# Gated slot attention with a router: the order of logits, projections, softmax, ranks and choice is changed

**Profiler page.** One profiled execution on the slowest core, in us unless ns is written; L12 is line 12 of the kernel. 1 busy time (PEld: TensorE's weight loads), 2 busy tenths in 40 slices (PEclk: granted clock), 3 DMA queues, 4 the chain that ended last, 5 costly groups with the idle time before them and its releaser, 6 DMA issues.

```text
span 559.9 us, 12730 instructions
## 1 busy us (share of the span) xinstructions
PE 437.8 (78%) x3429; PEld 378.3 (68%) x3429; DVE 373.0 (67%) x1565; ACT 225.4 (40%) x624; POOL 182.5 (33%) x235
## 2 busy tenths in 40 slices
PE   0698999998989999841999994588898508999960
PEld 0376787877777878631999994366676408999950
DVE  4436757465757574734688884689887565888863
ACT  1536535343434353221677772011111005777730
POOL 4799020202020202022255453004423432455440
PEclk9879969596969696965899998555655557999995
DMA  7940000000000000002222222300000022222218
GB/s 152 312 103 2 1 20 2 20 1 21 1 20 1 20 2 20 1 21 71 56 71 66 69 68 64 116 0 30 29 21 20 33 64 54 68 75 66 71 38 225
DMA packets 41050, 29.31 MB, mean 52 GB/s; under 512 B 5936, under 2 KB 37456, under 8 KB 41008
## 3 DMA queue, kind: packets, MB, share of 16 engines
q1 hardware_dynamic: 30336, 16.66, 11.9%
q0 software_dynamic: 4544, 9.38, 4.7%
q10 hardware_dynamic: 6128, 2.76, 1.9%
HBM read 16.23 MB, written 12.55 MB: 51 GB/s over the span
## 4 chain that ended last, share of the span: by engine, by line
PE 62%; DVE 17%; issue 7%; ACT 6%; DMA 5%; POOL 1%; DVEq 0%; ACTq 0%; SPq 0%; POOLq 0%
PE banks L1456 13%; PE banks L1466 12%; PE banks L907 3%; PE banks L789 3%; PE banks L917 3%; PE banks L814 2%; PE banks L1641 2%; PE banks L1640 2%; PE banks L825 2%; PE banks L857 2%; DMA results<-expert_results 2%; PE banks L869 2%; PE banks L1639 2%; PE banks L1448 2%; PE banks L1656 2%
## 5 line engine op out<-in xcount | busy, mean ns | idle before, releaser
L635 POOL DMA_INDIRECT expert_inputs<-ro_rows,ro_slots x64 | 63.8, 996 | 251.6 <-DVE ro_slots L629 237.0
L1435 POOL DMA_INDIRECT expert_results<-ex_y,ex_to x78 | 75.8, 972 | 97.5 <-DVE ex_y L1512 87.2
L1456 PE MATMUL banks<-ex_x_t,ex_w_of_tile 128*128 128x128 f32 x624 | 86.3, 283 | 1.4 <-ACT ex_x_t L1543 1.4
L1466 PE MATMUL banks<-ex_w_of_tile,ex_h 128*128 128x128 f32 x624 | 83.0, 276 | 0.8 <-DVE ex_h L1493 0.8
L1456 PEld LDWEIGHTS banks<-ex_x_t,ex_w_of_tile 128*128 128x128 f32 x624 | 79.1, 199 | 2.8 <-ACT ex_x_t L1543 2.8
L1466 PEld LDWEIGHTS banks<-ex_w_of_tile,ex_h 128*128 128x128 f32 x624 | 76.2, 193 | 1.3 <-issue 1.2
L1547 ACT COPY ex_w_of_tile<-w 128x512 f32 x78 | 48.3, 619 | 15.6 <-DVE plan L684 15.6
L1493 DVE TENSOR_SCALAR ex_h<-banks,b 128x128 f32<-128x128 f32 x156 | 46.7, 340 | 7.9 <-PE banks L1456 7.9
L1555 ACT ACTIVATE ex_h<-banks,b 128x128 f32<-128x128 f32 x156 | 48.4, 361 | 2.3 <-PE banks L1456 2.3
L1543 ACT COPY ex_x_t<-banks 128x128 f32<-128x128 f32 x78 | 20.8, 266 | 52.9 <-PE banks L1448 52.9
L1448 PE MATMUL banks<-const,ex_x_in 128*128 128x128 f32 x78 | 22.1, 283 | 23.4 <-issue 12.4
(11 more groups left out here) (256 smaller groups left out, 928.9 us busy)
## 6 DMA issues: line engine op xcount, KB each, us to landing
ex_x_in<-expert_inputs SPq DMA_DIRECT2D x78, 65.0 KB
w<-in_L_ffn_W_dram SPq DMA_DIRECT2D x1, 2048.0 KB, 9.6
w<-in_L_ffn_W_dram SPq DMA_DIRECT2D x8, 256.0 KB, 7.2
results<-expert_results SPq DMA_DIRECT2D x6, 256.0 KB, 4.7
expert_results<-ex_y,ex_to POOLq DMA_INDIRECT x78
expert_inputs<-zero_rows SPq DMA_DIRECT2D x2, 520.0 KB, 9.2
expert_inputs<-ro_rows,ro_slots POOLq DMA_INDIRECT x64, 2.4
results<-expert_results SPq DMA_DIRECT2D x2, 512.0 KB, 6.4
```

Of the source, the lines that this page charges most:

```text
L635: self.nc.gpsimd.indirect_dma_start(rows_out[:, :], bass.IndirectOffsetOnAxis(ap=self.slots[n.par][:, 2 * u + k:2 * u + k + 1], axis=0), s ...
L1435: nc.gpsimd.indirect_dma_start(rows_out[:, :], bass.IndirectOffsetOnAxis(ap=to[j][:], axis=0), y[j][:], None).then_inc(stored[j], 16)
L1456: mm = pe.matmul(h_ps[j % 2][f // 2][:, P * (f % 2):P * (f % 2) + P], w1[j % GROUP][:, P * f:P * f + P], x_t[j % 2][:], start=True, stop=True)
L1466: mm = pe.matmul(y_ps[j % 2][:, 0:D], h[j % 2][:, f, :], w2[j][:, D * f:D * f + D], start=(f == 0), stop=(f == FB - 1))
```

**Timings so far.**

- time, median of 3 runs (lowest to highest): 562.36 us (561.62 to 564.59)
- the profiled execution: its time, its span: 561.75 us, 559.9 us
- PE, DVE, ACT, POOL busy: 437.8, 373.0, 225.4, 182.5 us (78%, 67%, 40%, 33% of the span)
- the chain that ended last, by engine: PE 62%, DVE 17%, issue 7%, ACT 6%, DMA 5%
- mean granted clock of TensorE: 0.787

**Computes.**

```python
def _gsa_recurrence(q, k, v, s, g, scale):
    def step(carry, inp):
        hk, hv = carry
        q_t, k_t, v_t, s_t, g_t = inp
        ge = jnp.exp(g_t)
        hk = hk * ge[:, :, None, :] + k_t[..., :, None] * s_t[..., None, :]
        logits = jnp.einsum('bhk,bhkm->bhm', q_t * scale, hk)
        p = jax.nn.softmax(logits, axis=-1)
        hv = hv * ge[..., :, None] + s_t[..., :, None] * v_t[..., None, :]
        o_t = jnp.einsum('bhm,bhmv->bhv', p, hv)
        return ((hk, hv), o_t)
...
q = _swish((x @ Wq).reshape(b, t, H, K))
k = _swish((x @ Wk).reshape(b, t, H, K))
v = (x @ Wv).reshape(b, t, H, V)
f = jax.nn.log_sigmoid((x @ Wf).reshape(b, t, H, M)) / GATE_LOGIT_NORMALIZER
s = 1.0 - jnp.exp(f)
o = _gsa_recurrence(q, k, v, s, f, scale=K ** (-0.5))
o = o * jax.lax.rsqrt(jnp.mean(o * o, axis=-1, keepdims=True) + NORM_EPS) * g_norm_w
return o.reshape(b, t, H * V) @ Wo
...
x = x + _L0_attn_a_ref(_layernorm(x, axis=-1), ...)
x = x + _L0_ffn_ref(_layernorm(x, axis=-1), ...)      # 8 experts, top 2 by the router
x = x + _L0_attn_b_ref(_layernorm(x, axis=-1), ...)   # state space
x = x + _L0_ffn_ref(_layernorm(x, axis=-1), ...)
```

**Patch.** On the PE the products of slots and pair come first among the logits, then those of the states; the projections of the next pair follow the logits; ranks move from ahead of the outputs to behind the attention matrix; the updates move ahead of the output's transpose; the unread products ahead of the weights' transposes go from 5 to 4, and 3 are new ahead of the weights by slots. DVE and ACT take the softmax of pair n ahead of the gates of pair n+1, and choice, margin and place later.

```diff
@@ -857,29 +857,27 @@
                     mm = pe.matmul(out, slot[n.par][:, u, M * h:M * h + M], kv[n.par][:, u, h], start=True, stop=True)
             mm.then_inc(s.u_ps, 1)
 
-        def raw_logits(n, u):
-            if u == 0:
-                wait(pe, s.sq, n.n)
-                wait(pe, s.on, n.n)
-                wait(pe, s.a_sb, n.n + 1)
+        def logits_of_pair(n):
+            for u in range(2):
+                for b in range(B):
+                    for h in range(H):
+                        rows, at = slice(64 * b, 64 * b + 64), 256 * u + M * h
+                        pe.matmul(e_ps[rows, at:at + M], a_sb[rows, u, h % 2, h // 2, :],
+                                  slot[n.par][rows, u, M * h:M * h + M], start=(u == 0 and h == 0), stop=False,
+                                  skip_group_check=True)
+
+        def logits_of_state(n, u):
             wait(pe, s.sk_sb, n.n * 2 + u + 1)
-
             for h in range(H):
                 at, e = 256 * u + M * h, h % 2
-                pe.matmul(e_ps[:, at:at + M], q_t[n.par][:, u, e, h // 2, :], sk_sb[u][:, M * e:M * e + M],
-                          start=(u == 0 and h == 0), stop=False, skip_group_check=True)
-            for b in range(B):
-                for h in range(H):
-                    rows, at = slice(64 * b, 64 * b + 64), 256 * u + M * h
-                    mm = pe.matmul(e_ps[rows, at:at + M], a_sb[rows, u, h % 2, h // 2, :],
-                                   slot[n.par][rows, u, M * h:M * h + M], start=False, stop=True,
-                                   skip_group_check=True)
+                mm = pe.matmul(e_ps[:, at:at + M], q_t[n.par][:, u, e, h // 2, :], sk_sb[u][:, M * e:M * e + M],
+                               start=False, stop=True, skip_group_check=True)
             if u == 1:
                 mm.then_inc(s.r_ps, 1)
 
         def weights_transposed(n):
             wait(pe, s.st_sb, n.n + 1)
-            keep_busy(pe, m, f_ps, 5)
+            keep_busy(pe, m, f_ps, 4)
             wait(pe, s.pw, n.n + 1)
             for u in range(2):
                 for p in range(2):
@@ -888,8 +886,9 @@
             mm.then_inc(s.pt_ps, 1)
 
         def weights_by_slots(n):
+            wait(pe, s.t1, n.n + 1)
+            keep_busy(pe, m, g_ps, 3)
             wait(pe, s.pt_sb, n.n + 1)
-            wait(pe, s.t1, n.n + 1)
             for u in range(2):
                 for p in range(2):
                     for b in range(B):
@@ -935,14 +934,18 @@
 
         def body(n):
 
+            wait(pe, s.sq, n.n)
+            wait(pe, s.on, n.n)
+            wait(pe, s.a_sb, n.n + 1)
             state_transposed(n, 0)
+            logits_of_pair(n)
+            logits_of_state(n, 0)
+            state_transposed(n, 1)
             if not is_last(n):
                 x_transposed(n.step(1))
-            raw_logits(n, 0)
-            state_transposed(n, 1)
+            logits_of_state(n, 1)
             if not is_last(n):
                 project(n.step(1))
-            raw_logits(n, 1)
             wait(pe, s.sk_sb, n.n * 2 + 2)
             if not is_first(n):
                 r.tensor_transposed(pe, n.step(-1))
@@ -951,22 +954,23 @@
             if not is_first(n):
                 r.tensor_logits(pe, n.step(-1))
             weights_transposed(n)
+            weights_by_slots(n)
             if not is_last(n):
                 gate_sums(n.step(1))
-            weights_by_slots(n)
+            outputs_of_states(n, parts[:-1])
+            outputs_of_pair(n)
+            if not is_last(n):
+                if not is_first(n):
+                    wait(pe, r.s.logits, n.n)
+                span_sums(n.step(1))
+                slots_transposed(n.step(1))
+                attend(n.step(1))
+                wait(pe, s.d_sb, n.n + 2)
             if not is_first(n):
                 r.tensor_ranks(pe, n.step(-1))
-            outputs_of_states(n, parts[:-1])
-            if not is_last(n):
-                wait(pe, r.s.moved, n.n)
-                span_sums(n.step(1))
-            outputs_of_pair(n)
-            if not is_last(n):
-                slots_transposed(n.step(1))
-                attend(n.step(1))
-            o_transposed(n)
             if not is_last(n):
                 updates(n.step(1))
+            o_transposed(n)
             project_out(n)
 
         pe.wait_ge(loads.const, 16)
@@ -1123,26 +1127,24 @@
                 residual(n.step(-1))
                 r.vector_norm(dve, n.step(-1), s.x1)
                 r.vector_normed(dve, n.step(-1))
+            softmax_in(n)
+            softmax_out(n)
             if not is_last(n):
                 gates_and_values(n.step(1))
-            softmax_in(n)
-            if not is_last(n):
+                cap_sigmoids(n.step(1))
                 softplus(n.step(1))
-                cap_sigmoids(n.step(1))
-            softmax_out(n)
+            mask_b(n)
             if not is_last(n):
                 gated(n.step(1))
+                slots(n.step(1))
             if not is_first(n):
                 r.vector_choose(dve, n.step(-1))
-            mask_b(n)
-            if not is_first(n):
-                r.vector_place(dve, n.step(-1))
-            if not is_last(n):
-                slots(n.step(1))
             out_norm_start(n)
             if not is_last(n):
                 carry_state(n)
             out_norm(n)
+            if not is_first(n):
+                r.vector_place(dve, n.step(-1))
 
         nc.vector.memset(st0[:], 0.0).then_inc(s.st0, 1)
         nc.vector.memset(r.before[:, 0, :], 0.0)
@@ -1262,30 +1264,29 @@
 
         def body(n):
             state_transposed(n, 0)
+            state_transposed(n, 1)
             if not is_last(n):
                 x_transposed(n.step(1))
-            state_transposed(n, 1)
             if not is_first(n):
                 r.scalar_norm(act, n.step(-1))
+            probabilities(n)
             if not is_last(n):
                 exps(n.step(1))
             if not is_first(n):
                 r.scalar_transposed(act, n.step(-1))
             if not is_last(n):
                 exps_transposed(n.step(1))
-                log1(n.step(1))
-            probabilities(n)
-            if not is_last(n):
-                sigmoids(n.step(1))
             weights_transposed(n)
             if not is_last(n):
+                log1(n.step(1))
+                sigmoids(n.step(1))
                 decays(n.step(1))
+                spread_q(n.step(1))
+            squares(n)
             if not is_first(n):
                 r.scalar_margin(act, n.step(-1))
             if not is_last(n):
                 span_decays(n.step(1))
-                spread_q(n.step(1))
-            squares(n)
             output_rstd(n)
             if not is_last(n):
                 slots_transposed(n.step(1))
```

**Effect.** The edit saved 3.0% of the run time.

The changed kernel took 541.72 us (median of 4 runs, 539.05 to 543.02), the kernel before, on the same chips, 561.99 us (557.90 to 564.59). The ratio is 0.9702, 95% interval 0.9650 to 0.9753. The profiled execution of after has a span of 541.2 us, against 559.9 us.

A forecast was written before the change was run, and what follows sets the result against it. Attention pairs were taken as bound by PE and a PE, ACT, DVE chain taking turns, then a PE block long through low clock. 3.5 x 5 + 3.5 x 0.5 saves about 19 us, expert stages unchanged: 543 us, range 526 to 561.

The forecast's parts named there:

- outputs near 15 us: Attention stage: by the forecast's durations, outputs can start near 15 us into the pair, against 16.3 us before.
- the block behind them about 8.5 us at clock 1.00: PE work from outputs to pair end, ranks now inside: 13 us block takes about 8.5 us if clock stays 1.00.
- the pair about 23.5 us: Attention pair whose clock stays at 1.00 from the outputs on: about 23.5 us long, 5 us saved.
- the clock hold in half of the seven pairs: Attention stage: clock expected to hold in about half of seven pairs; 3.5 x 5 + 3.5 x 0.5, about 19 us saved.
- The router's wait may drop the clock as the old trough did: PE after projections waits for router's x_t copy, about 8 to 9.5 us into pair; 1.5 us, nearly the old trough's length.
- A pair whose clock falls saves only 0.5 us: Attention pair, clock falling in the block from the outputs on: about 28 us long, 0.5 us saved.
- A pair whose clock holds saves 5 us: Attention pair, clock staying at 1.00 in the block from the outputs on: about 23.5 us long, 5 us saved.
- Seven unread products fill waits: PE in each pair: seven unread products fill waits later than the one for the router's x_t copy; no separate size given.
- The earlier start of the softmax is a gain: Before the softmax: exps, cap and value copies leave the path, about 1.4 us earlier start, now set by router's norm rows.
- The last pair, for which the forecast has no loss: Attention stage, eight pairs: savings of 5 or 0.5 us forecast over seven pairs; no separate loss stated for the last.

**Why the prediction of the time was right, and which of its steps failed.**

**The main cause** is that the router's ranks and choice no longer stand ahead of the attention's outputs. With that move alone, in the kernel before, the time went from 560.2 us to 533.4 us; with the rest of the change and the ranks where they were, it went from 558.7 us to 591.8 us. In the full change the rest gave part of the gain back: it took 541.7 us, its order with the old products 540.4 us.

**How the move pays.** Before, the PE waited 1.3 us in each pair for DVE to finish the choice, though the outputs don't need it. It waited 0.7 us for copied weights shortly before. Behind this trough, the stretch with both waits, the granted clock was 0.51 for 10.4 us of a 27.8 us pair. After, in a pair whose clock was 1.00 throughout, the outputs begin at 15.2 us in place of 16.0 us, which is 0.8 us; what follows them takes 8.2 us in place of 11.8 us, which is 3.6 us, with 0.55 us of ranks now inside it. The sum is the 4.4 us from 27.8 us to 23.4 us. Five unchanged groups of matmuls in that part went from 8.84 us to 4.87 us. So at least four fifths of the gain of such a pair is clock. That the clock has this price is shown apart from any reordering: with 4 and 3 unread products in two waits of the old order the mean clock over the pairs rose from 0.81 to 0.91, four of six pairs took 24.8 us, and the kernel 547.6 us. With the move of the ranks alone a pair at clock 1.00 took 21.65 us and its outputs began at 14.0 us: 2 us of the 6 us come from the earlier outputs, the rest from what follows them.

**The forecast of 543 us in 526 to 561 us held** (541.7 us). Its terms for a pair were good: outputs near 15 us (15.2 us), the block behind them about 8.5 us at clock 1.00 (8.2 us), the pair about 23.5 us (23.4 us). It had the clock hold in half of the seven pairs behind the first; it held throughout in three of them. That this half came true is luck, as the falls didn't begin where the forecast looked for them (below).

**Steps that failed:**

- *The router's wait may drop the clock as the old trough did, an even chance in each pair.* The wait came as foreseen in kind: the router's transposed copy stands behind probabilities and exps on ACT, and the PE waits up to 1.2 us for it (forecast 1.5 us). But in none of the six pairs that another follows did a fall begin there. The two falls in them began 19 us into the pair, behind 3.4 us in which the PE was busy throughout in outputs and span sums. With the order changed and the old 5 products the same wait left the clock at 0.99 over these pairs, better than in the change itself (0.93).
- *A pair whose clock falls saves only 0.5 us.* No pair had the low clock over its whole last block. One low stretch of 17.3 us lay over the end of one pair and the start of the next; they took 26.1 us and 26.7 us, 1.6 us and 2.5 us less than the same pairs before. A third pair with a fall of 3.4 us took 24.9 us, 2.8 us less.
- *A pair whose clock holds saves 5 us.* Such pairs saved 4.4 us to 4.5 us. The forecast took its rows of before from the longest pair (29.2 us, low clock for 13.7 us); the other five routed ones took 27.7 us or 27.8 us.
- *Seven unread products fill waits.* The three ahead of the weights by slots do: they end with ACT's copy of the transposed weights, for which the PE would wait anyway. The four ahead of the transposes of the weights don't: they come behind the router's logits, which wait for the router's transposed copy, and by then the weights are ready. The transposes start at 118.40 - 107.57 = 10.8 us, exactly where they started before (94.97 - 84.18 = 10.8 us), although the softmax starts 2.1 us earlier (4.7 us in place of 6.8 us; forecast 1.4 us). The softmax's whole lead is spent there. With no unread product a pair at clock 1.00 took 21.5 us, with five 23.8 us. The kernel without them took 536.1 us, but its runs spread over 528.2 to 542.4 us, so that a gain of the whole kernel isn't shown.
- *The earlier start of the softmax is a gain.* With the old 5 products in both, late ranks in the old order gave 533.4 us and pairs of 21.65 us; the rest of the new order on top of that 540.4 us and 23.8 us (ratios to before 0.9419 to 0.9627 and 0.9600 to 0.9752, which just overlap). The traces name the 2.15 us of such a pair. The weights' transposes start at 11.3 us in place of 10.7 us, behind the router's logits and five products. The gate sums stood in the wait for the copied weights and now stand behind the weights by slots, so that from these to the outputs it is 2.4 us in place of 0.9 us. And the updates no longer cover ACT's copy of the transposed output, for which the PE waits up to 0.5 us. Taken without the late ranks, logits first cost 5.9% (591.8 us against 558.7 us), since the choice came at about 18.5 us into the pair and ranks and outputs waited up to 3.2 us for it.
- *The last pair, for which the forecast has no loss.* It lost 3.2 us of what the others had gained. The clock fell to 0.50 just ahead of a wait of 2.5 us for the router's copy. The router's logits start 1.4 us later into the pair than before, they and four products at the low clock take 4.4 us in place of 2.9 us with five, and the outputs end 2.1 us later; it would be more if the ranks still stood ahead of them. The choice, now ahead of the output norm, makes the way from the last output to the norm 2.4 us in place of 1.6 us.

So the total fell close to the middle partly because errors cancelled: the pairs with falls saved more than foreseen and the first pair 1.5 us that weren't counted, while the pairs without a fall saved less and the last pair lost 3.2 us.

**What stays open.** Why the clock still falls after the change isn't settled: the profile shows the PE busy ahead of these falls. Nor is its dependence on the products: with the same order its mean over the whole span was 0.811 to 0.820 in four runs with 4 and 3 products, and 0.826 to 0.835 in four runs with 5, though fewer of the PE's waits are filled then. Late ranks with no or fewer products, the router's copy moved ahead of the exps, and the new order with the gate sums back in their wait were not tried.

The Trainium skill, "TensorE: Matmul & The Clock Gate", in "HAM oscillation — how this bites in real kernels", describes a loop whose wait in every turn makes the next stretch of matmuls start at the lower clock, so that the price is paid in each turn. The trace before agrees: in each of the six routed pairs that another pair follows, a low stretch of 10.2 us or 13.7 us follows the waits. The page's example waits for a DMA, longer than its matmuls run; here it is a wait of 1.3 us, beside one of 0.7 us. Neither the change nor the ranks' move alone agrees: their falls in these pairs began behind 3.3 us to 3.4 us of products without a wait.

**What to carry to other kernels.**

When an engine in a software pipeline waits for a side result (here the router's choice) ahead of work that doesn't need it, move the side result behind that work; and look at the granted clock behind the wait, as most of its price may stand there. Before moving a piece, ask which wait it had been filling: the gate sums and the updates each filled one, and their move opened it. Move one part at a time: the part that carried this change was hidden behind another that cost 7 us. Unread products are free only in a wait that really ends later than they do; read from the chain whether they became part of it.

**What the runs showed of the hardware that was not expected.**

- How busy the PE was in a trough didn't decide whether its clock fell. Before, 2.23 us busy of 3.50 us was followed by 0.51 over the next 10.4 us. In the changed order with 5 products, 1.87 us busy of 3.40 us was followed by 1.00 over the next 8.5 us, and by 1.00 in all but one short stretch of the pairs. In the changed order without products one and the same trough, 1.10 us busy of 3.40 us in 8 matmuls, was followed by 0.50 in one pair and by 1.00 in the next. What tells them apart these runs don't show.
- The clock also fell with no trough ahead of it. In the change the PE was busy in all 3.40 us ahead of the fall to 0.51 for 17.3 us; with late ranks alone in all 3.30 us ahead of 0.50 for 6.7 us. Both times it was mostly the outputs (products whose moving operand is 64 x 32 or 128 x 32 elements) and the span sums. So the busy time of the profile isn't what the clock follows.
- Once fallen, the clock stayed at 0.51 for 10.4 us before, although the PE was busy in all 10.40 us of it. The same in the change: 0.51 over 17.3 us with 16.84 us busy. Before, a short wait was thus paid for over a long busy stretch, at half the speed (1.2 GHz in place of 2.4 GHz) in work that has no wait in it.
- Keeping the clock up isn't worth any price: with the three waits of the old order filled the mean clock over the pairs was 0.96, higher than with late ranks alone (0.93), and yet the kernel took 555.3 us against 533.4 us.
